# GNN layers: other order and more groups in the woven passes, own product on pairs of row slots, bias by a mixing matrix, whole rows stored

### What is the reference?

```
def gin(x):      # layer 0
    m = relu(x[src] + edge_attr);  return (1 + eps) * x + segment_sum(m, dst)
def appnp(x):    # layer 1: ten steps
    f = x
    for _ in range(10): f = 0.9 * segment_sum(f[src] * edge_weight, dst) + 0.1 * x
    return f
def rgcn(x):     # layer 2: 8 edge types, two weight matrices each
    h1 = relu(einsum('ni,rij->nrj', x, weight1) + bias1);  h2 = einsum('nrj,rjo->nro', h1, weight2)
    return relu(segment_sum(h2[src, type] * edge_weight1, dst) + bias2)
def edgeconv(h): # layer 3
    e = (h[dst] - h[src]) @ theta_w.T + theta_b + h[src] @ phi_w.T + phi_b
    return where(isneginf(segment_max(e, dst)), 0, segment_max(e, dst))
for layer in (gin, appnp, rgcn, edgeconv):
    x = layernorm(x + layer(x))
```

### What does the change do?

- 36 instead of 44 groups of the second stage run before the levels (`FIRST` 9), so 64 instead of 56 go into the seven passes; the passes are all written out; each has one lone group (the first two) and eight woven ones. The least number of list turns is five instead of four; here the list has five in both.
- In a slot, TensorE's and VectorE's parts are cut and ordered anew.
- The own product (theta on x3) takes two row slots at a time: two transposes of 96 columns and two products with a block-diagonal matrix `thi2`, instead of four and four.
- The way back to rows is a product with `mixer` (identity, and bias2 in the row of ones between the two halves) instead of transposes; `add_bias` goes, and ScalarE copies both halves.
- The first stage stores all 147 words of each gathered row, the second stage loads them whole.
- The left-over turns of the parent gather are issued ahead of the turns without a gather.

```diff
 EARLY = 32
-FIRST = 11
+FIRST = 9
+WOVEN = 4
 HALF = LINE // 2
...
         node_rows = nodes.rearrange("(n w) -> n w", w=NW)
-        edges = dram("edges", ((EP + 1) * PW,))
-        lone_rows = edges[0:EP * PW].rearrange("(e w) -> e w", w=PW)
+        lone_rows = dram("lone_rows", (EP, NW))
         rt_rows = dram("rt_rows", (EP + 1, 2 * F))
...
                     sp.dma_start(pmt[RK - 1:RK, :], a["below"]).then_inc(s_const, 16)
+                    for h in range(2):
+                        sp.dma_start(thi2[XB:XB + 1, h * F:(h + 1) * F], a["theta_b"].partition_broadcast(1)).then_inc(s_const, 16)
+                        sp.dma_start(thi2[XB + 1:XB + 2, h * F:(h + 1) * F], a["phi_b"].partition_broadcast(1)).then_inc(s_const, 16)
+                    sp.dma_start(mixer[0:F, 0:F], a["ident"][0:F, 0:F]).then_inc(s_const, 16)
+                    sp.dma_start(mixer[F:F + 1, 0:F], a["bias2"].partition_broadcast(1)).then_inc(s_const, 16)
+                    sp.dma_start(mixer[RS:XL, RS:XL], a["ident"][0:F, 0:F]).then_inc(s_const, 16)
                     for t, n in wide_consts:
...
                     sp.dma_start(upper_rows[0:1, :], zrow[:, 0:PW]).then_inc(s_fill, 16)
-                    sp.dma_start(edges[EP * PW:(EP + 1) * PW].rearrange("(o w) -> o w", o=1), zrow[:, 0:PW]).then_inc(s_fill, 16)
                     for z in layer.values():
...
                         nc.scalar.copy(rec[s][:, :, :, 1:6], fixed3[:, :, bass.ds(g * T * 5, T * 5)].rearrange("p k (t w) -> p k t w", w=5)).then_inc(s_rec, 1)
-                        act.dma_start(cells(lone_rows, g, 0, 0, PW), gb[s][:, :, F:F + PW]).then_inc(s_lsw[s], 16)
+                        act.dma_start(rows(lone_rows, g), flat(gb[s])).then_inc(s_lsw[s], 16)
...
             dve.wait_ge(s_total, 16)
-            nc.vector.tensor_scalar(extra[:, :], total[:, :], float(GE * LU[k] - 1 - 3 * GE * LU[k]), float(GE * LU[k]) if k == 2 else 0.0, ALU.add, ALU.max).then_inc(s_cnt, 1)
+            nc.vector.tensor_scalar(extra[:, :], total[:, :], float(GE * LU[k] - 1 - 3 * GE * LU[k]), float(GE * LU[k] * (WOVEN - 2)) if k == 2 else 0.0, ALU.add, ALU.max).then_inc(s_cnt, 1)
             dve.wait_ge(s_cnt, 1)
...
-            xa, ls, rt = st("xa", PW), st("lsb", PW), st("rt", 2 * F)
+            xa, ls, rt = st("xa", PW), st("lsb", NW), st("rt", 2 * F)
             x2d, x3d, xo = st("x2d", F), st("x3d", F), st("xob", F)
...
             hm = [slots(f"{tag}hm{b}", [P, GE], n=RC, scope=scope) for b in range(2)]
-            mw, dT = (slots(f"{tag}{n}", [w, GE], n=2, scope=scope) for n, w in (("mw", F), ("dT", RS)))
+            mw, dT = slots(f"{tag}mw", [F, GE], n=2, scope=scope), slots(f"{tag}dT", [P, GE // 2], n=2, scope=scope)
             big = {k: sets(scope, (f"{tag}by", f"{tag}bd", f"{tag}bq"), [P, T, F], k) for k in (2, 3, 4)}
...
                     wait(sp, s_cols, g - U + 1)
-                    sp.dma_start(ls[s][:, :, :], cells(lone_rows, o, 0, 0, PW)).then_inc(s_ls[s], 16)
+                    sp.dma_start(flat(ls[s]), rows(lone_rows, o)).then_inc(s_ls[s], 16)
                     wait(sp, s_m, g - U + 1)
...
                     wait(act, s_th, g - 1)
-                    nc.scalar.copy(dT[b][0:F, :], psD[0:F, :]).then_inc(s_dT, 1)
+                    nc.scalar.copy(dT[b][0:XB, :], psD[0:XB, 0:GE // 2]).then_inc(s_dT, 1)
...
                     g = i * U + s
-                    act.wait_ge(s_rb, g + 1)
+                    act.wait_ge(s_rows, g + 1)
                     wait(act, s_y4, g - U + 1)
                     wait(act, s_rtw[s], 16 * i)
-                    nc.scalar.copy(rt[s][:, :, F:2 * F], psR[:, :, RS:XL]).then_inc(s_rc, 1)
+                    nc.scalar.copy(rt[s][:, :, :].rearrange("p t (h f) -> p t h f", h=2), psR.rearrange("p t (h f) -> p t h f", h=2)[:, :, :, 0:F]).then_inc(s_rc, 1)
...
                     part(lambda *z: hidden(*z, RC - HB, RC), i, s, 0, end)
+                    part(lambda *z: square(4, *z), i, s, 3, end)
                     part(lambda *z: square(3, *z), i, s, 2, end)
-                    part(lambda *z: square(4, *z), i, s, 3, end)
+                    part(lambda *z: root(4, *z), i, s, 3, end)
                     part(lambda *z: root(3, *z), i, s, 2, end)
-                    part(lambda *z: root(4, *z), i, s, 3, end)
                     part(copy_rows, i, s, 1, end)
...
                     pe.sem_inc(pe_turn, 1)
-                    to_columns(psT, ls[s], XB).then_inc(s_cols, 1)
+                    to_columns(psT, ls[s], XB, F).then_inc(s_cols, 1)
...
                     pe.sem_inc(pe_turn, 1)
-                    to_blocks(psD, x3d[s]).then_inc(s_d, 1)
+                    for h in range(2):
+                        last = nc.tensor.transpose(psD[0:XB, h * P:(h + 1) * P], x3d[s][:, 2 * h:2 * h + 2, :].rearrange("p t f -> p (t f)"), ident[:, :])
+                    last.then_inc(s_d, 1)
...
                     pe.sem_inc(pe_turn, 1)
-                    for t in range(T):
-                        last = nc.tensor.matmul(psTh[:, t, :], dT[b][0:F + 2, t * P:(t + 1) * P], thi[:, :], start=True, stop=True)
+                    for h in range(2):
+                        last = nc.tensor.matmul(bank[7][:, h * XB:(h + 1) * XB], dT[b][0:XB + 2, h * P:(h + 1) * P], thi2[:, :], start=True, stop=True)
                     last.then_inc(s_th, 1)
...
                     pe.sem_inc(pe_turn, 1)
-                    to_rows(psR, sc[b], XL).then_inc(s_rows, 1)
-
-                def head(i, s, end=None, between=None):
+                    for t in range(T):
+                        last = nc.tensor.matmul(psR[:, t, 0:XL], slot(sc[b], t), mixer[:, :], start=True, stop=True)
+                    last.then_inc(s_rows, 1)
+
+                def head(i, s, end=None):
                     part(columns, i, s, 0, end)
                     part(second, i, s, 1, end)
-                    if between is not None:
-                        between()
+
+                def tail(i, s, end=None):
                     part(cols_d, i, s, 3, end)
                     part(first, i, s, 0, end)
-
-                def tail(i, s, end=None):
                     part(own, i, s, 3, end)
...
-                def add_bias(i, s):
-                    g = i * U + s
-                    dve.wait_ge(s_rows, g + 1)
-                    wait(dve, s_rtw[s], 16 * i)
-                    nc.vector.tensor_tensor(rt[s][:, :, 0:F], psR[:, :, 0:F], bias2[:, :].unsqueeze(1).to_broadcast([P, T, F]), ALU.add).then_inc(s_rb, 1)
-
                 def norm3(i, s):
...
                     ln[3].turn(g)
-                    dve.wait_ge(s_rb, g + 1)
+                    dve.wait_ge(s_rc, g + 1)
                     dve.wait_ge(s_x2, g + 1)
...
-                def tail(i, s, end=None):
+                def middle(i, s, end=None):
                     part(norm4, i, s, 3, end)
-                    part(add_bias, i, s, 1, end)
                     part(norm3, i, s, 2, end)
+
+                def spreads(i, s, end=None):
+                    part(lambda *z: spread_of(4, *z), i, s, 3, end)
                     part(lambda *z: spread_of(3, *z), i, s, 2, end)
-                    part(lambda *z: spread_of(4, *z), i, s, 3, end)
+
+                def ends(i, s, end=None):
                     part(norm3_end, i, s, 2, end)
...
                 dve.wait_ge(s_ones, 1)
-                return head, tail
+                return head, middle, spreads, ends
...
                         both(i, s)
+                with eng.Fori(m + 1, last) as q:
+                    for s in range(U):
+                        rest(q, s)
                 with eng.Fori(m, FIRST) as i:
...
                 drain(alone, FIRST, depth)
-                with eng.Fori(m + 1, last) as q:
-                    for s in range(U):
-                        rest(q, s)
                 return m, last
...
             C = LU[2]
+            alone = ((NT - FIRST) * U - (STEPS - 3) * C * WOVEN) // (STEPS - 3)
+            more = (NT - FIRST) * U - (STEPS - 3) * (C * WOVEN + alone)
+            assert alone > 0
+
+            def lead(k):
+
+                start = k * (C * WOVEN + alone) + min(k, more)
+                return list(range(start, start + alone + (1 if k < more else 0)))
+
+            def beside(k):
+
+                start = lead(k)[-1] + 1
+                return list(range(start, start + C * WOVEN))
+
             turns, turns_of, back, begun, part, drained = loops(C)
...
                             stage(0, 1)
-                            body(2 * k, 0)
-                            body(2 * k, 1)
+                            for g in lead(k):
+                                body(*divmod(g, U))
                             if mode != "first":
...
                                     wait(act, s_rst[b], (k + 1) * n * 16)
-                            for j in range(3):
-                                for s in range(2):
-                                    load(j, s)
```

(187 more changed lines are left out.)

### What did one profiled run look like?

How to read it: one execution, slowest core, us unless ns; L and a number is a source line. 1 busy time by engine, 2 the same in 40 slices (tenths; PEclk the granted TensorE clock), 3 DMA queues, 4 the chain that set the end, 5 groups by cost and what they waited for, 6 DMA issues and landing times. The chain is left out here.

```text
span 4387.9 us, 59752 instructions
## 1 busy us (share of the span) xinstructions
PE 2507.7 (57%) x9482; PEld 1192.0 (27%) x9482; DVE 2866.6 (65%) x7406; ACT 1336.5 (30%) x4703; POOL 2744.2 (63%) x2688
## 2 busy tenths in 40 slices
PE   4720000677775888648564576687765005995664
PEld 2510000333332443312111233333332002333332
DVE  7989998788884887758532466676665224663333
ACT  0023333455553554312111232333332112441111
POOL 4747772766663777567475455556557675656776
PEclk9965555899997999879877677787776557995555
DMA  6947776999997555256422544434443353331111
GB/s 223 406 131 216 217 219 185 169 173 174 175 174 139 158 147 159 76 121 164 100 67 50 130 103 98 111 105 103 97 102 60 107 158 73 72 66 41 38 36 27
DMA packets 551451, 567.25 MB, mean 129 GB/s; under 512 B 273534, under 2 KB 466118, under 8 KB 546318
## 3 DMA queue, kind: packets, MB, share of 16 engines
q1 hardware_dynamic: 364786, 407.47, 32.4%
q0 software_dynamic: 92160, 94.65, 15.2%
q10 hardware_dynamic: 94372, 63.79, 6.4%
HBM read 278.82 MB, written 293.36 MB: 130 GB/s over the span
## 5 line engine op out<-in xcount | busy, mean ns | idle before, releaser
L496 POOL DMA_INDIRECT xdst<-in_x,dstc x400 | 456.8, 1142 | 233.0 <-issue 191.0
L282 POOL DMA_INDIRECT gb<-nodes,ib x400 | 385.0, 963 | 264.4 <-ACT ib L862 151.5
L266 PE MATMUL bank<-ident,act 128*99 128x128 f32 x400 | 72.1, 308 | 660.7 <-ACT act L899 660.7
L302 PE MATMUL bank<-chosen,rec 128*6 128x512 bf16 x1200 | 316.0, 419 | 0.6 <-ACT packed L890 0.6
L276 PE MATMUL bank<-ident,scan 99*128 99x99 f32 (+2 forms) x1120 | 198.8, 305 | 166.9 <-DVE scan L2136 126.5
L1255 POOL DMA_INDIRECT out<-e_xob,e_ob x224 | 226.4, 1011 | 105.8 <-issue 65.5
L282 POOL DMA_INDIRECT ugb<-nodes,ib x160 | 157.1, 982 | 182.1 <-ACT ib L1953 96.5
L276 PEld LDWEIGHTS bank<-ident,scan 99*128 99x128 f32 (+2 forms) x1120 | 156.7, 212 | 345.4 <-issue 345.4
L282 POOL DMA_INDIRECT cgb<-layer,ib x160 | 176.2, 1101 | 115.0 <-ACT ib L2370 68.5
L295 PE MATMUL bank<-l_chosen,l_rec 128*3 128x512 f32 x480 | 245.6, 660 | 0.2 <-DVE l_chosen L289 0.2
L1255 POOL DMA_INDIRECT out<-b_xob,b_ob x176 | 186.4, 1059 | 80.6 <-issue 51.4
(11 more groups left out here) (332 smaller groups left out, 7359.5 us busy)
## 6 DMA issues: line engine op xcount, KB each, us to landing
nodes<-wt SPq DMA_DIRECT2D x40, 1286.2 KB
parents<-zeros SPq DMA_DIRECT2D x21, 960.0 KB
edges<-gb ACTq DMA_DIRECT2D x100, 194.0 KB
upper_rows<-tb SPq DMA_DIRECT2D x100, 194.0 KB
deep_sum<-zeros SPq DMA_DIRECT2D x20, 960.0 KB
layer<-zeros SPq DMA_DIRECT2D x20, 960.0 KB
kb<-edge_keep SPq DMA_DIRECT2D x100, 192.0 KB
nx<-in_x ACTq DMA_DIRECT2D x40, 420.0 KB
```

Of the source, the lines that this page charges most:

```text
L266: last = nc.tensor.transpose(slot(dst_ps[0:w, :], t), rows_sb[:, t, c0:c0 + w], ident[:, :])
L282: yield nc.gpsimd.indirect_dma_start(out=dst[s][:, t, 0:width], out_offset=None, in_=table, in_offset=bass.IndirectOffsetOnAxis(ap=ib[s][: ...
L302: last = nc.tensor.matmul(ps[0:w, :], rec[:, k, t, :], chosen[:, t, :], start=t == 0 and k == 0, stop=t == T - 1 and k == K3 - 1)
L496: nc.gpsimd.indirect_dma_start(out=xdst[:, k * F:(k + 1) * F], out_offset=None, in_=a["x"], in_offset=bass.IndirectOffsetOnAxis(ap=dstc[:, ...
```

### What were the times without the change?

| what | us |
|---|---|
| measured, median of three (lowest, highest) | 4356.94 (4356.3, 4357.44) |
| the profiled execution's own time | 4389.72 |
| its span in the profile | 4387.9 |
| busy: TensorE, its weight loads | 2507.7, 1192.0 |
| busy: VectorE, ScalarE, GpSimd | 2866.6, 1336.5, 2744.2 |

### What was expected?

The prediction took no engine as full in a woven slot, with VectorE's 10.4 us as floor. From 4357 us it took 100 (stage ahead of the levels), 67 (passes) and 10 (whole rows): 4180 us, range 4115 to 4245.

### What happened to the run time?

The kernel now needs 3.6% less time.

The kernel after takes 4198.98 us (median of four, 4195.84 to 4201.39), the kernel before in the same rounds 4357.19 us: ratio of after to before 0.9635, with a 95% interval of 0.9618 to 0.9651. The forecast was 4180 us, range 4115 to 4245. In later rounds, where the kernel before took 4375.03 us, the kernel after took 4201.2 us (0.9609, 0.9593 to 0.9625).

A forecast was written before the change was run, and what follows sets the result against it.

The forecast's parts named there:

- No engine is full in a woven slot; VectorE waits 2.58 us for the own product behind the scan it just issued; the new order fills it: Woven slots of the seven passes: other work fills VectorE's wait for the own product, taking the slot from 13.7 to 11.8 us.
- The last pass is like the others: Seven passes: each, the last included, was taken to get 11 us shorter, -77 in seven, with +10 for one group left over.
- VectorE's 10.4 us are the floor: Woven slots of the passes: VectorE's busy time of 10.4 us in 14 us was taken as the least slot length.
- Eight groups fewer ahead of the levels save 80 us, and the passes take them in nearly free: Stage ahead of the levels: groups 10.0 us apart, eight fewer save 80 us; per pass, eight slots instead of six add 12.
- The left-over parent gather beside the remaining groups saves 20 us: End of the stage ahead of the levels: VectorE idles 40.4 us; fetching parent rows beside remaining groups saves 20 us net.
- The whole rows save 10 us: First stage: storing whole rows in fewer, longer pieces may free a little DMA time, -10 us.
- The pair products and the mixing matrix: Woven slots: bias dropped, about 0.3 us; fewer matmuls for the own product, while mixing matmuls cost TensorE some tenths.
- The forecast slower end: Passes: mixing matmuls and half-clock TensorE make woven slots 15.5 us, passes about 140 us longer, time about 4395 us; slower 0.06.

### Why was the prediction right, and where its steps missed?

The forecast was 4180 us (4115 to 4245) and the kernel took 4199 us, 158 us less than before. The main cause is the new order of work in the woven slots, which took a wait between VectorE and TensorE out of each: with the old order alone put back the kernel took 4338.9 us, about 135 us more by its ratio to the kernel before, and the new order alone (with the passes written out) took 103 us off the kernel before. That the sum came so near is in part luck: in the traces the first stage and the passes gave more than forecast (40 instead of 10 us, of which 18 are the profiled execution's, and 86 instead of 67), the stage ahead of the levels less (67 instead of 100). The steps of the prediction, each in a few words:

- *No engine is full in a woven slot; VectorE waits 2.58 us for the own product behind the scan it just issued; the new order fills it*: right, and mis-sized. The forecast took the slot from 13.7 to 11.8 us; its mean in passes one to six went from 13.3 to 10.6. TensorE's half was undervalued. Before, it waited 1.98 us for VectorE's scan in turn, and its granted clock over woven slots was 0.82, a mean between its levels of 1.2 and 2.4 GHz. With the new order the clock was 0.98 to 1.00. In the kernel that changes the order alone, the same 208 matmuls of five slots took 47.8 instead of 54.7 us. So filling the waits also gave back clock. The Trainium skill (TensorE: Matmul & The Clock Gate, Part 1: The HAM clock gate) says that a clock gate ahead of the array is set by how busy the array has been recently; the traces agree in direction, 0.82 at 84% busy and 1.00 at 97%.
- *The last pass is like the others*: implied by multiplying by seven, and wrong. GpSimd issues twelve indirect transfers per slot there, one every 1.31 us (15.7 us), and the slots take 15.9 us. The order of VectorE's work does not help: with the order alone changed the last pass took 169.6 us instead of 170.3, while the others went from 129.4 to 113.8. With two more woven groups it takes 180.3. Over the passes that makes six times 16 us less and once 10 us more, 86 us, where seven times 11 less and 10 more for the one group left over were forecast.
- *VectorE's 10.4 us are the floor*: half a microsecond too high. They were read in a window of 14 us, a little more than a slot; over five slots VectorE was busy 9.9 us in each before, and 9.5 after, without the bias. The quick slots take 10.2 us, the slower ones wait up to 1.5 us for gathered rows. TensorE, busy 9.8 us in each after, is by now as full as VectorE.
- *Eight groups fewer ahead of the levels save 80 us, and the passes take them in nearly free*: right about the first, roughly about the second. With 44 groups ahead of the levels again the kernel was about 57 us slower: that stage took 79 us more, the passes 25 us less.
- *The left-over parent gather beside the remaining groups saves 20 us*: wrong, and the reason why the stage ahead of the levels came out 67 us shorter and not 100. The gather delayed a load that stands behind it in SyncE's order; VectorE waited 37.11 us for that load. With the gather put back at the end the kernel took 4190.27 us, about 15 us less by ratio. The prediction took the gather as free beside the groups. It looked neither at the order of the queue that issues the loads nor at GpSimd, which had no room: it issued a transfer every 1.3 us through the whole wait, with the scatters of earlier groups between the gathers.
- *The whole rows save 10 us*: right way, half the size. Back to back, the kernel with 97 words of each row stored row by row took 4219.69 us and the one with whole rows 4201.2. The DMA engines' share from 800 to 1300 us of the first stage was 1.03 before (0.84 after), which the prediction had not read: they were full. The Trainium skill (DMA: Bandwidth & Descriptors, Specifications) gives 512 B as the least transfer for full rate; the pieces grew from 388 to 2352 B, and the queue's share fell from 23.9% to 15.1% with 1.6 times the bytes, which agrees.
- The pair products and the mixing matrix were taken as about even on TensorE and 0.3 us less on VectorE; with the products on single row slots, rows by transposes and the bias on VectorE again, the kernel was about 27 us slower (slots 11.2 instead of 10.6).
- The forecast slower end (mixing matmuls at half clock, slots of 15.5 us) did not come: TensorE ran at the full clock in passes one to six. Its own terms add up to 4387 us rather than the 4395 given.

The single effects do not add up: undone one by one they come to about 135 + 57 + 27 + 18 - 15 = 222 us, against 158 to 174 measured. At least part of that is that the order and the move of groups need each other: with the old order a pass took 137.0 us with eight woven groups and 129.4 with six, with the new order 113.5 and 111.2.

### What carries over to other kernels?

When two engines in one slot wait for each other's newest result and neither is full, reorder before making instructions cheaper: give each engine the result of the step before while the other makes the new one. Price every mode of a loop on its own (here the last pass, bound by GpSimd's issues), and before putting a gather ahead of other work, look at what the issuing engine's queue holds behind a wait and whether the gathering engine has room. Where the DMA share of a stage is near one, fewer and longer pieces can pay even with half again the bytes.

### What did the runs show of the hardware that was not expected?

- Fewer waits raised TensorE's granted clock in the same work from 0.82 to 1.00, and the same 208 matmuls took 47.8 instead of 54.7 us.
- Storing 147 instead of 97 words per row, but in pieces of four rows, lowered the store queue's share of the DMA engines by 9 points and raised the rate of the stage from 180 to 205 GB/s (the kernel after with and without narrow rows, in the same rounds; 174 in the trace of before).
- GpSimd issued an indirect transfer of 128 rows about every 1.3 us, so twelve of them per slot made slots of 15.9 us.
- The kernel before took 4357 us in one set of rounds and 4371 to 4375 in three later ones, on three chips, while the kernel after took 4199 and 4201; the cause was not looked for.
